# A power on constants ahead of the layer norm, two weight residues moved to GpSimd, and one more step with whole weights

### Which function is being tuned?

```python
def _gate(x, gate_w, gate_bias):                       # 32 experts, 4 groups
    scores = sigmoid(einsum('th,eh->te', x, gate_w))
    scores_choice = scores + gate_bias[None, :]
    group_scores = top_k(scores_choice.reshape(T, 4, 8), 2)[0].sum(-1)
    ...                                                # the best 2 groups stay, of them the best 8 experts
    topk_w = take_along_axis(scores, topk_idx, axis=1)
    return topk_idx, topk_w / (topk_w.sum(-1, keepdims=True) + 1e-20) * 2.5

def _mlp(x, wg, wu, wd):                               # width 64 per expert, 128 shared
    return (silu(x @ wg.T) * (x @ wu.T)) @ wd.T

x = x + 0.5 * ffn(layernorm(x))                        # routed experts, and the shared one
x = x + attention(layernorm(x), W_qkv, W_out)          # 16 heads of 64, rotary, causal
x = x + 0.5 * ffn(layernorm(x))                        # x: (16, 512, 128) float32
```

### Which lines change?

GpSimd fills one more column (the epsilon) and makes a power of two constant tiles into a scratch tile ahead of all else; its memset of the causal mask comes there too. It then makes the low parts of chunks 1 and 2, around the scores, instead of VectorE. Step 3 uses whole weights, like steps 0 and 6 to 10. VectorE's routing steps 3 and 4 (the maxima and group scores) stand behind the product of step 0, and steps 9 to 17 behind that of step 1. The warming products are given by columns instead of by number, with 512 columns three times, which is what they had.

```diff
-WHOLE_GATES = (0, 6, 7, 8, 9, 10)
+WHOLE_GATES = (0, 3, 6, 7, 8, 9, 10)
+KEEP_COLS = (512, 512, 512)
...
+        eps_col = sb("eps_col", [P, 1])
...
-                def keep_warm(count):
-                    for _ in range(count):
-                        nc.tensor.matmul(gate_ps[0][:], center[:], x_tile(0), start=True, stop=True)
+                def keep_warm(cols):
+                    nc.tensor.matmul(gate_ps[0][:, 0:cols], center[:], x_tile(0)[:, 0:cols], start=True, stop=True)
...
-                pe.wait_ge(filled, 2)
+                pe.wait_ge(filled, 3)
                 pe.wait_ge(first_consts, 16 * len(FIRST))
                 center_mm(0)
-                keep_warm(1)
+                keep_warm(KEEP_COLS[0])
                 var_mm(0)
-                keep_warm(1)
+                keep_warm(KEEP_COLS[1])
                 rstd_mm(0)
-                keep_warm(1)
+                keep_warm(KEEP_COLS[2])
                 logits_mm(0)
...
                 def chunk_low(c):                      # on GpSimd
                     pool.wait_ge(staged[c], 16)
                     pool.wait_ge(chunk_hi, chunks_done(c))
-                    pool.wait_ge(chunk_lo, chunks_done(c) - 1)
+                    need(pool, chunk_lo, chunks_done(c) - 1)
                     tt(w_chunk(c, 1), staged_chunk(c), w_chunk(c, 0).bitcast(F32), ALU.subtract).then_inc(chunk_lo, 1)
...
                 nc.gpsimd.memset(minus_half[:], -0.5).then_inc(filled, 1)
-                pool.wait_ge(filled, 2)
+                nc.gpsimd.memset(eps_col[:], EPS).then_inc(filled, 1)
+                nc.gpsimd.memset(causal[:, 0:T - P], 0.0).then_inc(cleared, 1)
+                pool.wait_ge(filled, 3)
+                tt(w_sum1[:], minus_half[:], eps_col[:].broadcast_to([P, SUB]), ALU.pow)
                 rstd_step(0)
+                chunk_low(CHUNK_ORDER[0])
                 pool.wait_ge(route_consts, 16 * len(ROUTE))
                 scores_of(0)
-                nc.gpsimd.memset(causal[:, 0:T - P], 0.0).then_inc(cleared, 1)
+                chunk_low(CHUNK_ORDER[1])
...
-                PLAN = {(0, 0): (0, 9, 13), (0, 1): (0, 14, 17), (0, 2): (0, 18, 22), (0, 3): (0, 23, 25),
+                PLAN = {(0, 0): (0, 3, 4), (0, 1): (0, 9, 17), (0, 2): (0, 18, 22), (0, 3): (0, 23, 25),
...
                 take_var(0)
-                chunk_low(CHUNK_ORDER[0])
                 scale(0)
                 dve.wait_ge(xn_hi_up, 1)
                 nc.vector.tensor_sub(xn_parts[0][1][:], xn[0][:], xn_parts[0][0][:].bitcast(F32)).then_inc(xn_lo_up, 1)
                 routing(0, 0, 2)
-                chunk_low(CHUNK_ORDER[1])
                 dve.wait_ge(route_consts, 16 * len(ROUTE))
-                routing(0, 3, 4)
                 steps, layer = steps_of(0)
```

More of the change, by code:

```diff
@@ L1247, in _ @@
                     const(act, name, route_consts)
-                act.wait_ge(filled, 2)
+                act.wait_ge(filled, 3)
                 nc.scalar.activation(silu_logit[:, 0:1], mean_col[:], ACT.Silu)
@@ L1414, in scale @@
                     nc.vector.tensor_mul(xn[n % 2][:], cen[:], norm_ps[n][:]).then_inc(normed, 1)
[L1416 to L1419, removed]
                 def piece_low(c):
```

### What did one profiled run look like?

The page is one execution under the profiler, slowest core; times in us unless marked ns, Lnnn a source line. Parts: engine busy times, 40 slices in busy tenths (PEclk is TensorE's granted clock), DMA queues, the critical chain, the costliest instruction groups (busy, mean ns, idle before and its releaser), DMA issues.

```text
span 361.9 us, 6554 instructions; the slowest of 8 cores (359.1 to 361.9 us)
## 1 busy us (share of the span) xinstructions
PE 343.8 (95%) x2086; PEld 220.6 (61%) x2086; DVE 262.2 (72%) x783; ACT 206.2 (57%) x518; POOL 171.6 (47%) x139
## 2 busy tenths in 40 slices
PE   5899999999998999999999999998899999999996
PEld 2565566778864555555554556644455688775883
DVE  0596589669877878858886778779783457987564
ACT  3382121556657776737774786557794355546551
POOL 0317600178984546545555245544701187535860
PEclk9889999999899999999999999999999899999999
DMA  7920693378000100000011111212223550003610
GB/s 183 341 96 15 196 307 129 94 206 232 3 0 1 32 32 29 31 31 23 23 56 54 54 61 60 58 60 61 89 61 110 180 169 1 3 0 121 194 44 29
DMA packets 16834, 31.40 MB, mean 87 GB/s; under 512 B 3520, under 2 KB 5184, under 8 KB 16416
## 3 DMA queue, kind: packets, MB, share of 16 engines
q1 hardware_dynamic: 16080, 30.78, 27.8%
q10 hardware_dynamic: 720, 0.20, 0.3%
HBM read 26.97 MB, written 4.00 MB: 86 GB/s over the span
## 4 chain that ended last, share of the span: by engine, by line
PE 80%; ACT 8%; DVE 8%; issue 3%; DMA 1%; DVEq 0%; ACTq 0%
PE misc_ps L959 8%; PE weights_or_transposed L937 5%; PE up_or_scores L639 4%; PE out_or_transposed L807 4%; PE misc_ps L972 4%; PE gate_or_scores L639 4%; PE up_or_scores L641 4%; PE up_or_scores L640 4%; PE gate_or_scores L641 4%; PE gate_or_scores L640 4%; ACT stage L1191 3%; PE out_or_transposed L639 3%; PE out_or_transposed L640 3%; PE out_or_transposed L641 3%; PE up_or_scores L911 3%; PE gate_or_scores L911 3%
## 5 line engine op out<-in xcount | busy, mean ns | idle before, releaser
L1280 POOL TENSOR_TENSOR hidden_lo<-hidden,hidden_hi 128x512 fp32r<-128x512 f32 x44 | 57.2, 1299 | 76.3 <-ACT hidden_hi L1144 74.4
L1138 ACT ACTIVATE hidden<-gate_or_scores 128x512 f32<-128x512 f32 x60 | 35.9, 599 | 60.3 <-PE gate_or_scores L641 52.9
L1620 DVE TENSOR_TENSOR up_or_scores<-hidden,up_or_scores 128x512 f32<-128x512 f32 x41 | 28.4, 692 | 22.7 <-PE up_or_scores L641 18.6
L1201 ACT COPY e_cols<-weights_or_transposed 128x512 f32<-128x512 f32 (+1 forms) x48 | 25.0, 521 | 32.6 <-PE out_or_transposed L937 32.2
L1353 POOL TENSOR_TENSOR swapped<-swapped,rot_k 128x512 f32<-128x512 f32 x16 | 20.4, 1276 | 45.8 <-DVE swapped L1659 45.8
L959 PE MATMUL misc_ps<-e_cols,v 128*64 128x512 f32 (+3 forms) x256 | 38.6, 440 | 0.0
L1670 DVE CUSTOM_DVE_ANT_0 up_or_scores<-up_or_scores,causal 128x256 f32<-128x256 f32 (+2 forms) x64 | 30.1, 522 | 6.3 <-PE up_or_scores L911 6.2
L1144 ACT CAST hidden_hi<-hidden 128x512 fp32r<-128x512 f32 x44 | 26.8, 619 | 12.2 <-PE out_or_transposed L641 6.3
L1670 DVE CUSTOM_DVE_ANT_0 gate_or_scores<-gate_or_scores,causal 128x256 f32<-128x256 f32 (+2 forms) x64 | 30.1, 521 | 4.0 <-PE gate_or_scores L911 3.9
L639 PE MATMUL gate_or_scores<-xn_hi,w 128*128 128x512 f32 x62 | 31.5, 508 | 0.0
L1353 POOL TENSOR_TENSOR swapped<-swapped,rot_q 128x512 f32<-128x512 f32 x16 | 20.4, 1274 | 20.0 <-DVE swapped L1659 18.5
(11 more groups left out here) (244 smaller groups left out, 884.0 us busy)
## 6 DMA issues: line engine op xcount, KB each, us to landing
v<-w_rows_scratch SPq DMA_DIRECT2D x62, 128.0 KB, 3.5
inv_bc<-inv_scratch SPq DMA_DIRECT2D x32, 128.0 KB, 2.9
own_tiles<-w_rows_scratch SPq DMA_DIRECT2D x28, 128.0 KB, 3.3
w_split_scratch<-w SPq DMA_DIRECT2D x3, 1024.0 KB, 10.3
w<-w_split_scratch SPq DMA_DIRECT2D x12, 256.0 KB, 3.2
stage<-in_w_ffn SPq DMA_DIRECT2D x2, 768.0 KB, 11.7
stage<-in_w_attn SPq DMA_DIRECT2D x3, 512.0 KB, 6.9
stage<-in_w_ffn SPq DMA_DIRECT2D x2, 576.0 KB, 8.6
```

The costliest lines, as they stand in the source:

```text
L1138: nc.scalar.activation(hidden_at(k)[:], gate_ps[k % 2][:], ACT.Silu).then_inc(silu_done, 1)
L1280: tt(lo[:], hidden_at(k)[:], hi[:].bitcast(F32), ALU.subtract).then_inc(lo_up, 1)
L1620: nc.vector.tensor_mul(unweighted[:], h[:], up_bank(k)[:]).then_inc(up_used, 1)
```

### What were the times without the change?

| | |
|---|---|
| median of 3 runs | 363.14 us (363.08 to 379.89) |
| the profiled execution | 363.65 us, span of its slowest core (core 6) 361.9 us |
| spans of the cores | 359.1 to 361.9 us; median of cores 0 to 3 359.3 us, of cores 4 to 7 361.2 us |
| mean granted TensorE clock | 0.992 on cores 0 to 3, 0.979 to 0.984 on cores 4 to 7 |
| busy over the span | PE 95%, VectorE 72%, ScalarE 57%, GpSimd 47% |
| chain that ended last | PE 80%, ScalarE 8%, VectorE 8% |
| PE busy, 20 to 30 us | 10.00 of 10.00 us |
| input ready for the logits | 12.60 us; logits begin on PE at 13.58 us |
| inverse of the logits ready | 16.30 us |
| GpSimd's score, choice | 16.44 for 1.39 us, 17.91 for 0.46 us |
| PE at step 3, step 4 | from 19.31 us, from 20.89 us |
| clock of core 0, 9 to 20 us | 1.00, with PE busy 1.91 of the 3 us from 9 to 12 |

### Did it help?

The edit cost 4.6% of the run time.

| | before | changed |
|---|---|---|
| device time, median | 363.08 us (362.14 to 379.89, 5 runs) | 380.03 us (378.30 to 380.73, 5 runs) |
| ratio | | 1.046, 95% interval 1.040 to 1.052 |
| spans of the cores in the profiled execution | 359.1 to 361.9 us | 357.0 to 376.5 us |

The time rose by 4.6% and lies 17 us above the top of the predicted range. In each of the five executions of the changed kernel at least one pair of cores had a lowered TensorE clock (mean 0.92), while four of the five of the kernel before took 362.14 to 363.14 us, so the ratio holds a disturbed kernel against one that mostly was not.

The account below looks back on a forecast made before the run. TensorE, the engine ending last, was taken to bound the kernel in its first 21 us. From 363.14 us, 2.0 us saved by the shorter gap and 0.5 us added by step 3 gave 361.6 us, range 360.4 to 363.0 us.

Parts of the forecast that it names:

- with a shorter gap I expect the slowest core to keep its clock: Between variance and transposes: idle time falls from 1.31 to about 0.5 us; transposes, warming product and logits save about 1.2 us.
- the fall to 0.50 behind an idle TensorE: Behind the idle time ahead of the transposes: warming product took 1.71 instead of 0.86 us, holding logits until 13.58 us.
- merely shift along: Stages behind the first 21 us: a fixed sequence, so what delays TensorE early reaches the end almost undiminished.
- slower by over 2%: Whole kernel, chance 0.01; strongest adverse way, 364.0 us: clock still falls, GpSimd's low part over 1 us late for step 4.
- the extra 0.8 us of the first power on GpSimd: Ahead of the transposes: first power 1.82 us, later one 1.02; a power on constants during input loading removes 0.80 us.
- TensorE waited for neither subtraction: VectorE loses two subtractions to GpSimd, neither waited for by PE; no saving was counted for them.
- 0.5 us more for whole products: Step 3: two whole products of 1.05 us instead of six of 0.26 us, adding 0.5 us.
- GpSimd's second low part: Behind the scores: takes 2.62 us from about 16.3 us, ending near 19.0, just as step 4 wants it about 19.4.

### Why was the prediction wrong, and what in it held?

**The time.** Forecast were 361.6 us, between 360.4 and 363.0; measured were 380.03 us. The main cause of the measured outcome is a stretch of 160 us, from 19.7 to 180 us, in which one pair of cores had a granted TensorE clock of 0.81: in the profiled execution these two took 376.5 and 376.4 us and the six others 357.0 to 359.1 us. The step that failed is "with a shorter gap I expect the slowest core to keep its clock". It looked at one way only to lose the clock, the fall to 0.50 behind an idle TensorE. The trace of the kernel before showed the other way as well: a clock of 0.81 on every core from about 20 to between 32 and 36 us, and on cores 4 to 7 twice more, for 8 to 9 us each. The forecast let everything behind the first 21 us merely shift along: its sum had 0.81 at nothing, without a reason, and no case in which such a stretch lasts 160 us. One of the three executions of the kernel before that were known by then had taken 379.89 us, yet "slower by over 2%" got a chance of 0.01. The stretch costs 18.1 us on a core whose TensorE is on the critical path (376.5 against 358.4 us).

**Does the change make it?** No part of it is needed and all of it is not enough. The kernel before, which has no part, was held in three of 11 executions on one chip and in three of 30 on another, at 380 to 405 us, and in the first measurement one of its five took 379.89 us. The changed kernel was held in two of six executions on the first of these chips; on a third neither was, in 12 executions of the changed kernel and 23 of the kernel before. With GpSimd's low parts alone it was two of four. With the power, the whole products or GpSimd's low parts undone, and with the power alone, none of 39 executions had it, but the changed kernel was not timed beside them, so they say of no part that it is to blame or is not. So the 1.046 is a comparison of five disturbed executions with a kernel of whose five one took as long. What stays open is why all five of the first were: that the change makes the stretch likelier on some chips isn't excluded, as five of five against one of five is a marked difference, while two of six against three of 11 is none.

The Trainium skill, on the page "TensorE: Matmul & The Clock Gate", section "Seeing it yourself", tells of a peak-current limiter that takes a whole die to 13/16 of the clock once three of its cores run dense matmuls, and holds it while the load lasts. By that rule 0.81 is this limiter, and its level agrees. Its reach doesn't: cores 0 and 1 were held while cores 2 and 3, of the same die, ran at 1.00, and the two were let go at 180 us with PE still busy 182.69 of the next 189 us.

**What the change is worth without the stretch.** 0.9938 (0.9925 to 0.9952) on one chip, which of 363.1 us is 2.2 us, and 0.9982 (0.9969 to 0.9996) on another, where the medians differ by 0.9 us. The forecast gain of 363.14 - 361.6 = 1.5 us lies between them, in part by luck: as told below, the power that was to give 0.8 of it gave nothing, and step 3 was priced from rows inside the stretch at 0.81. On the chip with 2.2 us the median of all cores' spans fell from 359.5 to 358.5 us and that of the slowest core from 361.1 to 359.0 us. So about half of the gain is that no core is left far behind.

The forecast expected such a gain, from a clock that no longer falls to 0.50 behind the idle time ahead of the transposes. That held: in the kernels with an idle time of 0.5 us or less there, no core of 56 profiled fell to 0.50 behind it, while two of eight did in each of the three kernels where it could last 1.1 us or more. But in 28 of 35 executions of the kernel before without a long stretch, on two chips, the slowest core was of another kind, with a mean granted clock of 0.998 or more. One of these is in the trace of the kernel with the power alone added: its products went on taking twice as long (2.05 instead of 1.10 us) until step 1, which began at 18.58 us, at a granted clock that reads 1.00 throughout. With VectorE's two subtractions in place step 1 began at about 17.5 us or later on five of 16 cores of two kernels, though at 16.0 us or earlier on all eight in the trace of the kernel before; with them on GpSimd it began on no core of 56 later than 16.4 us.

**The power.** The forecast took the extra 0.8 us of the first power on GpSimd for the price of being the first, which a power on constants ahead of it would pay. That reason was wrong. A power on constants took 1.02 us when it was the first of all, and the next one, under VectorE's subtraction of 0.96 us, still 1.68 us; with the power alone added the kernel took 362.04 us, no measurable gain (0.9969 to 1.0004). With VectorE's two subtractions moved to GpSimd and no power ahead, the first took 1.02 us. VectorE's subtraction beside it was what made GpSimd's power long, and what shortened it was the part of the change of which the forecast said that TensorE waited for neither subtraction. True of the wait for their output, that missed two others: the time that they cost GpSimd, and the time by which they put off the rest of VectorE's work, where TensorE waited 0.9 us for a product of the keys with them and 0.4 us without (core 0 of either kernel). With only that part undone the gain was zero (ratio 1.000). The Trainium skill says in "GPSIMD Engine Reference", section "Specifications", that GpSimd's access to SBUF is shared with VectorE and contended by VectorE instructions with two SBUF inputs, which these subtractions are; the traces agree, with 0.6 to 0.8 us more for a power and 0.9 us more for a product of 128 columns.

**Step 3.** Forecast were 0.5 us more for whole products, as a plain cost. Its rows, 1.05 and 0.26 us, stood inside the stretch at 0.81. At full clock the products take 0.86 us each against 0.23 us for each of six, 0.3 us more, but with the low part on GpSimd the six products wait 1.1 us for it. On a chip with full clock the whole products save: with step 3 put back in parts the kernel took 361.37 us, and with only the power left out, and the whole products kept, 360.81 us. On a chip with short stretches at 0.81 the step in parts was as good (362.45 against 362.63 us), and cores 4 to 7 then stayed at 0.998 or more instead of 0.992. The forecast for GpSimd's second low part, an end near 19.0 us with step 4 at 19.4 us, was measured as 18.40 and 19.07 us; on a core that began early step 4 did wait 1.0 us for it, but that core was not the slowest.

### What carries over to other kernels?

Before an instruction's extra time is put down to its being the first, look at what ran beside it on every core: one core of eight had the short power in the very kernel before, and its VectorE had started later. A subtraction whose result nobody waits for can still be on the critical path through the engine that it slows, and through what its own engine does next. Before a forecast is given a narrow range, account for the slowest execution among those at hand. And where a multi-core kernel's cores part by 5% with the same program, read the granted clock per core before any instruction, repeat both kernels on the same chip, and compare cores that kept their clock.

### What did the runs show of the hardware?

- A granted clock of 0.81 came in pairs of cores (0 and 1, 2 and 3, and so on), not by die. It lasted 4 to 15 us, 160 us, or for most of the kernel (403 us, mean clock 0.82), and which of these it was differed by chip: on one nearly every execution had only the short form, on two others most executions had none and some a long one.
- A GpSimd instruction that begins under a VectorE subtraction of two SBUF tiles takes nearly as much longer as the subtraction still lasts (a power begun 0.14 us into 0.96 us: 1.69 instead of 1.01 us); one that is already under way isn't touched (1.01 us, with the subtraction begun 0.18 to 0.67 us later).
- TensorE's products can take twice as long as later in the same kernel while the granted clock reads 1.00: a float32 product of 512 columns took 2.0 us at the start of every core and 1.0 to 1.1 us later, and one core of the kernel with the power alone changed over only at step 1, at 18.6 us.
- At 0.81 a whole float32 product takes 1.05 instead of 0.86 us, and an fp32r product 0.26 instead of 0.23 us, so the loss depends on which kind fills the time.
- VectorE's routing and GpSimd's low part ran side by side from 15.7 to 18.4 us, and the low part took 2.66 us, as the one in the kernel before did (2.62 us).
